# A fused attention and mixture-of-experts kernel: buffers for copied weights, order on VectorE, routed sums on GpSimd

### Which function is being tuned?

```python
x = x + cross_attention(layernorm(x), ctx, mask)   # 16 heads of 8, 64 keys a batch
y = layernorm(x)
gate_probs = softmax(y @ Wg + bg)                  # 8 experts
_, top_idx = top_k(gate_probs, 2)
selected = gate_probs * one_hot(top_idx).sum(-2)
selected = selected / (selected.sum(-1, keepdims=True) + 1e-08)
h = gelu(einsum('bsf,efh->bseh', y, W1) + b1)      # 128 -> 512
expert_out = einsum('bseh,ehf->bsef', h, W2) + b2  # 512 -> 128
x = x + einsum('bsef,bse->bsf', expert_out, selected)
```

### What was edited?

- The fifth copied weight gets a buffer of its own, laid over x_sb and xn, which are no longer read by then; all five copies are issued in a row, none waits for a step.
- The row taking of a step (take_y) comes one step later on VectorE, and there ahead of the split of the slots instead of behind it.
- The sums of the routed rows move from VectorE to GpSimd, in whole-tile multiplications and additions, and their store is cut in two.
- In the attention stage the last batch's attention values come ahead of the places of batch 1, and its projection ahead of batch 2's turn; the gate's exponentials are taken from a separate tile, before the indices of the last batch.
- Small constants are made at the start; the splits of the expert weights go in two parts each, the first of them ahead of the residual input, which moves behind it.

```diff
-        x_sb = sb("x_sb", [P, T, D])
+        x_at = (nc.sbuf_base + 31) // 32 * 32
+        x_mem = sb("x_mem", [P, 2, T, D])
+        x_sb, xn = x_mem[:, 0, :, :], x_mem[:, 1, :, :]
+        w_last = nc.alloc_sbuf_tensor_at("w_last", [P, 2, HID + HID // P * D], F32R, offset=x_at)
...
-            return w_hl[:, n, which, :] if n < E else (w_dyn, w_dyn2)[(n - E) % 4 // 2][:, (n - E) % 2, which, :]
+            if n < E:
+                return w_hl[:, n, which, :]
+            if n == NB - 1:
+                return w_last[:, which, :]
+            return w_dyn2[:, n - E, which, :] if n - E < 2 else w_dyn[:, n - E - 2, which, :]
...
-            sp.wait_ge(out_ready, RT)
-            sp.dma_start(out_t[:, 0:RT, :], y_out[:, 0:RT, :]).then_inc(stored, 16)
+            for h in range(2):
+                sp.wait_ge(out_ready, h + 1)
+                sp.dma_start(out_t[:, RT // 2 * h:RT // 2 * (h + 1), :], y_out[:, RT // 2 * h:RT // 2 * (h + 1), :]).then_inc(stored, 16)
...
             link(own_ones(1))
+            link(own_ones(1 + GH))
             pool.wait_ge(var1, 1)
             rstd(mv1, rstd1, 0, TH).then_inc(rstd1_ready, 1)
             pool.wait_ge(rstd1_ready, 1)
-            link(own_ones(1 + GH))
...
-                pool.tensor_scalar(w_hl[:, e, 0, :], w_raw[:, e, 1, :], 1.0, 1.0, ALU.mult, ALU.mult).then_inc(whi_ready[e], 1)
-                pool.wait_ge(whi_ready[e], 1)
-                pool.tensor_tensor(w_hl[:, e, 1, :], w_raw[:, e, 1, :], w_hl[:, e, 0, :].bitcast(F32),
-                                   ALU.subtract).then_inc(wlo_ready[e], 1)
+                for c in (slice(0, HID), slice(HID, HID + CW)):
+                    pool.tensor_scalar(w_hl[:, e, 0, c], w_raw[:, e, 1, c], 1.0, 1.0, ALU.mult, ALU.mult).then_inc(whi_ready[e], 1)
+                for k, c in enumerate((slice(0, HID), slice(HID, HID + CW))):
+                    pool.wait_ge(whi_ready[e], k + 1)
+                    pool.tensor_tensor(w_hl[:, e, 1, c], w_raw[:, e, 1, c], w_hl[:, e, 0, c].bitcast(F32),
+                                       ALU.subtract).then_inc(wlo_ready[e], 1)
...
-                if i >= 4:
-                    pool.wait_ge(down_done, 2 * first_step(E + i - 4) + 2)
                 pool.wait_ge(table_ready, 3)
...
-            for i in range(min(4, DYN)):
+            for i in range(DYN):
                 dynamic_weights(i)
             for n in range(NB):
                 pool.wait_ge(y_copied, n + 1)
...
-                if n >= E and n + 4 - E < DYN:
-                    dynamic_weights(n + 4 - E)
+
+            pool.wait_ge(share_ready, 1)
+            pool.wait_ge(ld_first, 16)
+            def weighted(rows, k):
+
+                link(pool.tensor_tensor(rows, rows, share[:, 0:RT, k:k + 1].to_broadcast([P, RT, D]), ALU.mult))
+
+            weighted(y_first, 0)
+            link(pool.tensor_tensor(x1[:, 0:RT, :], x1[:, 0:RT, :], y_first, ALU.add))
+            pool.wait_ge(ld_second, 16)
+            weighted(y_second, 1)
+            for h in range(2):
+                t = slice(RT // 2 * h, RT // 2 * (h + 1))
+                pool.tensor_tensor(y_out[:, t, :], x1[:, t, :], y_second[:, t, :], ALU.add).then_inc(out_ready, 1)
...
             choose(1)
+            normed_values(3)
             places(1)
             second_norm(2)
-            normed_values(3)
             residual(3)
             choose(2)
...
-            choose(3)
-
-            link(dve.tensor_tensor(cand[:, :, 1, 1:2], cand[:, :, 1, 1:2], cand[:, :, 1, 0:1], ALU.subtract))
-            link(dve.tensor_tensor(cand[:, :, 0, :], cand[:, :, 0, :], cand[:, :, 1, 0:1].to_broadcast([P, T, E]), ALU.subtract))
-            dve.tensor_tensor(cand[:, :, 1, 0:1], cand[:, :, 1, 0:1], cand[:, :, 1, 0:1], ALU.subtract).then_inc(cand_less, 1)
+            largest(3)
+            link(dve.tensor_tensor(less[:, :, 0, :], cand[:, :, 0, :], cand[:, :, 1, 0:1].to_broadcast([P, T, E]), ALU.subtract))
+            dve.tensor_tensor(less[:, :, 1, 0:TOP], cand[:, :, 1, 0:TOP], cand[:, :, 1, 0:1].to_broadcast([P, T, TOP]), ALU.subtract).then_inc(cand_less, 1)
+            indices(3)
...
-            def combine():
-                dve.wait_ge(ld_first, 16)
-                for t in range(RT):
-                    dve.scalar_tensor_tensor(out=x1[:, t, :], in0=y_first[:, t, :], scalar=share[:, t, 0:1], in1=x1[:, t, :],
-                                             op0=ALU.mult, op1=ALU.add).then_inc(out_step, 1)
...
+            last = len(STEPS) - 1
             for st in range(len(STEPS)):
                 for j in (2 * st, 2 * st + 1):
                     hid_low(j)
...
+                    if j % 2 == 1 and st >= 2:
+                        take_y(st - 2)
                     if j % 2 == 1 and 0 <= st + 3 - LEAD < NB:
                         split_x(st + 3 - LEAD)
-                    if j % 2 == 1 and st >= 1:
-                        take_y(st - 1)
-            combine()
-            bias_y(len(STEPS) - 1)
-            take_y(len(STEPS) - 1)
+            bias_y(last)
+            take_y(last - 1)
+            take_y(last)
...
             ranks(1)
+            project(3)
             turn_x2(2)
             gates(2)
-            project(3)
             ranks(2)
```

More of the change, by code:

```diff
@@ L131, in build @@
         rstd1 = sb("rstd1", [P, T])
-        xn = sb("xn", [P, T, D])
         xnT = sb("xnT", [P, NH, HT])
@@ L160, in build @@
         place = sb("place", [P, RT, TOP], U32)
+        less = sb("less", [P, T, 2, E])
         gate = sb("gate", [P, T, 2, E])
@@ L188, in build @@
         w_raw = nc.alloc_sbuf_tensor_at("w_raw", [P, E, 2, HID + CW], F32, offset=w_at)
-        w_dyn = sb("w_dyn", [P, 2, 2, HID + CW], F32R)
+        w_dyn = sb("w_dyn", [P, DYN - 3, 2, HID + CW], F32R)
         w_dyn2 = q_st[:].rearrange("p g q -> p (g q)").rearrange("p (n a c) -> p n a c", n=2, a=2)
@@ L257, in build @@
         ld_first, ld_second = sem("ld_first"), sem("ld_second")
-        out_step, out_ready = sem("out_step"), sem("out_ready")
+        out_ready = sem("out_ready")
         x_t = x.rearrange("b (t p) d -> p (b t) d", p=P)
@@ L363, in _ @@
             sp.dma_start(y_second, y_slots[CAP:2 * CAP].rearrange("(t p) d -> p t d", p=P)).then_inc(ld_second, 16)
-            sp.wait_ge(out_ready, RT)
-            sp.dma_start(out_t[:, 0:RT, :], y_out[:, 0:RT, :]).then_inc(stored, 16)
+            for h in range(2):
+                sp.wait_ge(out_ready, h + 1)
+                sp.dma_start(out_t[:, RT // 2 * h:RT // 2 * (h + 1), :], y_out[:, RT // 2 * h:RT // 2 * (h + 1), :]).then_inc(stored, 16)
             sp.wait_ge(y_summed, TB * E)
             sp.dma_start(out_t[:, RT:T, :], x1[:, RT:T, :]).then_inc(stored_last, 16)
-            sp.wait_ge(stored, 16)
+            sp.wait_ge(stored, 32)
             sp.wait_ge(stored_last, 16)
@@ L446, in _ @@
             pool.wait_ge(v_filled, fills)
[L447 to L452, removed]
             pool.memset(blank[:], 0.0).then_inc(blank_ready, 1)
@@ L462, in _, with residual_input @@
             pool.memset(ones[:], 1.0).then_inc(tri_ready, 1)
+            def residual_input(h):
+                pool.wait_ge(ld_bo, 16)
+                pool.wait_ge(ld_x[h], 16)
+                t = slice(h * TH, (h + 1) * TH)
+                pool.tensor_tensor(xb[:, t, :], x_sb[:, t, :],
+                                   bo_bc[:].unsqueeze(1).to_broadcast([P, TH, D]), ALU.add).then_inc(xb_ready, 1)
             def split_weights(e):
                 pool.wait_ge(ld_w[e], 32)
-                pool.tensor_scalar(w_hl[:, e, 0, :], w_raw[:, e, 1, :], 1.0, 1.0, ALU.mult, ALU.mult).then_inc(whi_ready[e], 1)
-                pool.wait_ge(whi_ready[e], 1)
-                pool.tensor_tensor(w_hl[:, e, 1, :], w_raw[:, e, 1, :], w_hl[:, e, 0, :].bitcast(F32),
-                                   ALU.subtract).then_inc(wlo_ready[e], 1)
+                for c in (slice(0, HID), slice(HID, HID + CW)):
[4 more added lines that the diff above has]
+                                       ALU.subtract).then_inc(wlo_ready[e], 1)
             def second_rstd(b):
@@ L483, in send @@
                                                 x2n[:, t, k, :], None).then_inc(sent, 16)
-            for e in range(4):
+            split_weights(0)
+            residual_input(0)
+            residual_input(1)
+            for e in range(1, 4):
                 split_weights(e)
@@ L508, in _ @@
             for e in range(E):
-                pool.wait_ge(wlo_ready[e], 1)
-            for i in range(min(4, DYN)):
+                pool.wait_ge(wlo_ready[e], 2)
+            for i in range(DYN):
                 dynamic_weights(i)
@@ L620, in _ @@
             act.wait_ge(cand_less, 1)
-            act.activation(gate[:], cand[:], ACT.Exp).then_inc(gate_exp_done, 1)
+            act.activation(gate[:, :, 0, :], less[:, :, 0, :], ACT.Exp).then_inc(gate_exp_done, 1)
+            act.activation(gate[:, :, 1, 0:TOP], less[:, :, 1, 0:TOP], ACT.Exp).then_inc(gate_exp_done, 1)
```

(21 more changed lines are left out.)

### Where does the old version spend its time?

One profiled execution on the slowest core, in us unless ns is written; L12 is line 12 of the kernel. 1 busy time (PEld: TensorE's weight loads), 2 busy tenths in 40 slices (PEclk: granted clock), 3 DMA queues, 4 the chain that ended last, 5 costly groups with the idle time before them and its releaser, 6 DMA issues.

```text
span 183.1 us, 2683 instructions
## 1 busy us (share of the span) xinstructions
PE 137.3 (75%) x835; PEld 115.9 (63%) x835; DVE 124.7 (68%) x315; ACT 91.2 (50%) x203; POOL 92.5 (51%) x110
## 2 busy tenths in 40 slices
PE   4889269989798943898948788888884198887621
PEld 3554147567577632797848688788884198886520
DVE  4789868698899876426977967777665044456773
ACT  3269145665545230169636656676564047676300
POOL 7689999960532866489831044455555014640000
PEclk9999855999999995559999999999999759999995
DMA  4306999990000101018389800000010500006003
GB/s 136 100 0 110 281 341 338 342 309 27 2 0 0 48 30 44 15 44 204 77 268 402 347 21 29 22 23 23 30 33 8 229 0 4 0 0 170 2 4 115
DMA packets 19255, 19.13 MB, mean 104 GB/s; under 512 B 1937, under 2 KB 17084, under 8 KB 18602
## 3 DMA queue, kind: packets, MB, share of 16 engines
q1 hardware_dynamic: 16818, 11.57, 22.2%
q0 software_dynamic: 2048, 7.24, 11.4%
q10 hardware_dynamic: 376, 0.16, 0.3%
HBM read 7.82 MB, written 6.42 MB: 78 GB/s over the span
## 4 chain that ended last, share of the span: by engine, by line
PE 44%; DVE 34%; issue 12%; ACT 5%; DMA 2%; POOL 1%; DVEq 1%; POOLq 0%
PE bank L1232 18%; DVE k_blk L941 8%; PE bank L1218 8%; PE bank L1005 4%; DVE sumT L743 4%; DVE nmax L727 3%; PE bank L1199 3%; DMA x_sb<-in_x 2%; DVE x L923 2%; ACT q_st L559 2%; PE bank L1016 1%; PE bank L1066 1%; PE bank L1056 1%; PE bank L1187 1%; DVE stats L661 1%
## 5 line engine op out<-in xcount | busy, mean ns | idle before, releaser
L515 POOL DMA_INDIRECT y_slots<-y_rows,probs_mem x26 | 25.6, 984 | 40.3 <-DVE y_rows L917 36.3
L1232 PE MATMUL bank<-k_blk,w_hl 128*128 128x256 f32 x192 | 29.9, 292 | 12.3 <-DVE k_blk L941 12.3
L630 ACT ACTIVATE bank<-bank,bias_cols 128x256 f32<-128x256 f32 x64 | 26.0, 448 | 20.1 <-PE bank L1218 20.1
L1232 PEld LDWEIGHTS bank<-k_blk,w_hl 128*128 128x128 f32 x192 | 24.6, 188 | 15.7 <-issue 13.4
L941 DVE TENSOR_TENSOR k_blk<-bank,k_blk 128x512 fp32r<-128x512 f32 x42 | 28.6, 680 | 4.2 <-ACT k_blk L635 4.2
L635 ACT CAST k_blk<-bank 128x512 fp32r<-128x512 f32 x42 | 25.2, 602 | 0.0
L469 POOL TENSOR_TENSOR w_hl<-w_raw,w_hl 128x1024 fp32r<-128x1024 f32 x8 | 19.0, 2379 | 0.7
L1218 PE MATMUL bank<-x_hi,w_hl 128*128 128x256 f32 x64 | 16.6, 326 | 0.0
L917 DVE COPY y_rows<-bank 128x256 f32<-128x256 f32 x13 | 5.5, 425 | 15.6 <-PE bank L1199 15.2
L1056 PE MATMUL bank<-probs_mem,v_blk 128*128 128x256 f32 x64 | 15.5, 383 | 0.1
L482 POOL DMA_INDIRECT x_slots<-x2n,place x12 | 12.0, 996 | 6.9 <-DVE place L791 3.9
(11 more groups left out here) (167 smaller groups left out, 313.8 us busy)
## 6 DMA issues: line engine op xcount, KB each, us to landing
w_raw<-in_L_ffn_W SPq DMA_DIRECT2D x16, 256.0 KB, 5.6
x_slots<-blank SPq DMA_DIRECT2D x1, 3300.0 KB, 16.6
w_dyn<-w_hl POOLq DMA_DIRECT2D x3, 1024.0 KB, 4.9
q_st<-w_hl POOLq DMA_DIRECT2D x2, 1024.0 KB, 9.7
probs_mem<-x_slots SPq DMA_DIRECT2D x13, 132.0 KB, 2.4
x_sb<-in_x SPq DMA_DIRECT2D x2, 256.0 KB, 4.2
y_slots<-y_rows,probs_mem POOLq DMA_INDIRECT x26, 2.2
k_blk<-k_blk POOLq DMA_DIRECT2D x1, 384.0 KB, 4.1
```

The lines of the kernel that those rows point to most:

```text
L515: pool.indirect_dma_start(y_slots[:], bass.IndirectOffsetOnAxis(ap=x_in[:, n, s, P:P + 1].bitcast(U32), axis=0), y_rows[:, n % 4, s, :], N ...
L630: act.activation(bank[j % RING][:, cols], bank[j % RING][:, cols], ACT.Gelu_apprx_tanh, bias=b1_of(st, c0 + k)).then_inc(gelu_done, 1)
L1232: ins = pe.matmul(bank[5 - st % 2][:, 0:BS], weights_of(st, a)[:, w], h[:, j % RING, k * BS:(k + 1) * BS], start=(c0 + k == 0 and m == 0), ...
```

### How long did it take before?

| what | us |
|---|---|
| median of 3 runs | 186.71 |
| lowest and highest | 185.74, 186.94 |
| profiled execution, its own time | 184.96 |
| its span in the profile | 183.1 |
| busy: TensorE, weight loads, VectorE, ScalarE, GpSimd | 137.3, 115.9, 124.7, 91.2, 92.5 |

### What was predicted before the run?

TensorE was taken to set the pace of the expert steps, with VectorE releasing it. Gains of 7.2 + 4 + 1 + 1 = 13.2 us led to 173.5 us, range 168.5 to 179.5.

### What happened to the run time?

The changed kernel takes 168.38 us (median of 4 runs, 166.46 to 170.1) against 186.23 us before (median of 4 runs, the three in the table above and one of 185.07; highest 186.94): 17.85 us less.

A forecast was written before the change was run, and what follows sets the result against it.

The forecast's parts named there:

- The wait for the fifth copied weight: Expert steps: TensorE waits 5.68 us for the copy, its buffer coming free late; an own buffer returns about 7.2 us.
- The order of the row taking: VectorE, expert steps: taking rows behind the next low part mostly removes 0.49 us TensorE idle in some ten steps: 4 us.
- The routed sums on GpSimd: Tail: sums hold VectorE 3.2 us before the last bias; GpSimd needs about 7 us, begins one step later; 1 us gain.
- The attention stage and the early constants: Stages ahead of the experts: earlier constants and the last attention batch ordered by its own chain bring 1 us more.
- The way to be slower: GpSimd's late sums hold VectorE and outlast TensorE, weight copies delay row loads: 189 us; slower by over 1% given 0.03.

### Why was the prediction right about the direction and too cautious?

The forecast was 173.5 us with a range from 168.5 to 179.5; 168.38 us lies 0.12 us below the range. Timed again the same kernel took 169.0 us, so the distance from the range is within the scatter; the gap between the 13.2 us of the sum and the 17.85 us measured is not. The direction and one term were right, one term was much too small, one had the wrong sign, and one is not shown.

The main cause of the measured outcome is two things in the stretch of the expert steps, shown by putting these two alone into the kernel before. Then it took 165.96 us against 185.22 on the same chip, and the stretch from the first to the last down product fell from 91.4 to 73.4 us: the late fifth weight copy went (7.4 us), and the row taking on VectorE, which copies a routed step's results out or adds a dense step's to the sum, no longer holds up the low part of the next step's hidden values, for which TensorE waits (10.6 us).

- **The wait for the fifth copied weight: right in size, wrong in its reason.** The prediction took 15.17 us for two steps, where 8.00 would do, as 7.2 us to be had. With an own fifth buffer alone the two steps take 7.60 us and the stretch of the experts 7.4 us less. But the reason given was that the buffer comes free late. It came free at about 133.7 us of the trace, and the copy was issued at 141.40, because it stood behind the sends of two blocks in GpSimd's order. With the same four buffers and the copy issued two blocks earlier, at 134.95 us, the stretch is as short (84.0 us) as with the fifth buffer.
- **The order of the row taking: the step that failed.** The prediction let 0.49 us of idle time go "in some ten steps" and came to 4 us. Set against the kernel with only the own buffer, the order brings 84.0 - 73.4 = 10.6 us. In eleven routed steps it brought 5.5 us (44.27 to 38.73 us), about 0.49 in each. But the last six steps, the last block and the five dense ones, brought 4.5 us (20.82 to 16.33 us), which the sum had not counted; the first four brought the other 0.6. In the late steps more goes than the price of one taking. Where no split of slots comes before it, the taking itself waited 1.78 us for transposes that TensorE did late in the same step, and it held up the low part for which TensorE then waited. One step later it starts without a wait, and a dense step fell from about 3.8 to about 3.0 us. With the row taking put back into the changed kernel, routed steps are at 4.00 us again and the time at 176.29 us.
- **The routed sums on GpSimd: wrong in sign.** The prediction counted 1 us of gain for moving the routed sums off VectorE. It priced GpSimd well (7 us; 6.9 measured) and saw that the sums begin later, but did not follow when the rows land once everything else is faster. The last row copy is at 147.00 us; two sends, the loads and their landing put the first sum at 156.58, just as TensorE ends. So all 6.9 us are in the open, against 3.2 us on VectorE. With the sums back on VectorE the tail is 8.3 us instead of 10.7. With the old row order the same sums on GpSimd had time to hide, and the tail was 4.9 us.
- **The attention stage and the early constants: 1 us forecast, not shown.** The prediction said that part of the freed time would turn into other waits. The first down product came at 81.0 to 83.7 us in four traces with the old code of these stages, and at 81.9 to 85.4 us in four with the new. What was to be gained by the last batch's own chain is seen in the trace to turn into a new wait: its variances are ready at 69.49 us instead of 71.80, but GpSimd computes the reciprocal root after four sends that stand in front of it, at 72.56 instead of 71.89, and the last batch's normalised values come no earlier (73.60, 73.50 before). The kernel after, timeline:

```profile
69.24 0.25 DVE L689 BATCH_NORM_AGGREGATE mv<-stats 128x2 f32<-128x6 f32 x2
...
71.54 0.95 POOL L492 DMA_INDIRECT x_slots<-x2n,place  x1 [0.30 <-issue]
...
72.56 0.19 POOL L407 TENSOR_SCALAR rstd<-mv 128x2 f32<-128x2 f32 x1
...
73.60 0.60 DVE L787 TENSOR_SCALAR x2n_last<-x,mv,rstd 128x128 f32<-128x128 f32 x2 [1.45 <-POOL rstd L408]
```

  That wait is read from the trace; moving the root ahead of the sends was not tried.
- **The way to be slower came in one part of three.** It had GpSimd's sums start late and end well behind TensorE, hold VectorE by their operand traffic, and the five weight copies delay the row loads. The sums did end 6.8 us behind the last down products. But VectorE's last additions beside them take 0.61 us for two, as long as without any beside them in the kernel before (0.61), and the last copy was issued at 98.33 us, 53 us ahead of the row loads.

In the traces of the whole change the stretch of the experts gave 17.0 us (91.4 to 74.4; the two parts alone give 18.0), the stages ahead at most 1.4, and the tail took 2.6: 15.8 us. Medians moved by 17.85 us, and by 16.2 us when the whole change was timed again.

The Trainium skill's page "Perfetto Trace Analysis", section "Optimization Strategy", says that the same gap repeating on the engine that should be saturated can mean too few buffers. The same 0.49 us gap in every step was not that here: with a buffer of its own for the fifth weight alone the gap stayed at 0.49 us, and the order on VectorE closed it.

### What carries over to other kernels?

When the same short gap stands ahead of one engine's work in every step, look at what the releasing engine does just before, and whether that waits for the engine with the gap; putting it one step later, and ahead of work that waits anyway, was worth 10.6 us here, and with the sums on VectorE the tail did not grow (8.1 and 7.3 us). When a transfer is late, compare the time at which its buffer came free with the time of its issue before adding a buffer: the difference may be the queue in front of it. Before moving work to a slower engine off the critical path, follow its input to the time at which it lands in the new schedule, since a faster path elsewhere can leave that work exposed at the end.

### What did the runs show of the hardware that was not expected?

- A VectorE operation on two SBUF tensors was held until GpSimd's running two-tensor operation ended. In the kernel after, two of 8 columns each took 1.20 and 1.19 us beside GpSimd's subtractions, the second ending 0.02 us behind them (90.72 and 90.70), and one of 16 columns right behind them 0.17 us:

```profile
88.19 2.51 POOL L479 TENSOR_TENSOR w_hl<-w_raw,w_hl 128x512 fp32r<-128x512 f32 x2
88.29 1.20 DVE L918 TENSOR_TENSOR norm<-gate 128x8 f32<-128x8 f32 x1
89.53 1.19 DVE L919 SCALAR_TENSOR_TENSOR norm<-gsum,norm 128x8 f32<-128x8 f32 x1
...
90.99 0.17 DVE L921 TENSOR_TENSOR share<-gate,norm 128x16 f32<-128x16 f32 x1
```

  Before, with one subtraction of 1024 columns, one operation took 1.63 us and the next 0.17; the split weight subtractions caught two of them. The Trainium skill's "GPSIMD Engine Reference", section "Specifications", states that GpSimd's SBUF interfaces are shared with VectorE, with contention for VectorE instructions that have two SBUF inputs; the trace agrees (1.20 us beside the subtractions, 0.17 behind them), and the additions with one input in PSUM were not held (0.61 us for two).
- The routed sums took 6.9 us on GpSimd and 3.24 us on VectorE, a ratio of 2.1. That is not a ratio of like operations: VectorE multiplies and adds in one, GpSimd in two. Over 768 columns one GpSimd operation took 1.47 to 1.94 us, and VectorE's six 1.66 us. The Trainium skill's "GPSIMD Engine Reference", section "Engine selection", puts GpSimd at about half VectorE's speed for operations with two inputs; these sums do not show it, as their ratio comes mostly from the number of operations.
- The first load of the rows took 4.9 to 5.2 us from issue to landing in the two traces of the whole change and in the one with its sums back on VectorE, and 3.5 to 3.7 us in the five others. Why stays open.
- With the same code of the stages ahead, the first down product came at 81.0 us in one trace and at 83.2 to 83.7 in three others. From 25 to 42 us the mean granted clock (between levels of 1.2 and 2.4 GHz) was 0.89 in the first, 0.81 in two of the others and 0.88 in the third; from 42 to 60 us it was 0.91 in the third and 1.00 in the rest. So each of the three had a stretch at a lower clock than the first; what else differed, and why, stays open.
